# Order of GpSimd's and VectorE's work in an attention and graph layer kernel, with x reloaded in other steps

## The edit

In step 5 of each head but the last, GpSimd waits until VectorE has made its second copies (`packs_ready`), takes the row tile, then its own second set of copies, which stood in step 4 ahead of the row tile. VectorE keeps a weighed row in the step of its weighing, ahead of `pack`, and not at the start of the next step; in the last head it stays at the start of the next step. The table `LATER` is empty, so no row is weighed at another step. In the last head the four parts of x are loaded again in steps 12, 14, 16 and 18, in the order of their use and each with its own semaphore, and not in steps 6, 8, 10 and 12.

```diff
+    LATER = {}
+    def weigh_step(r):
+        return ROW_STEP[r] + TO_WEIGH + LATER.get(r, 0)
+    def kept_at(g):
+        return [r for r in range(RT) if weigh_step(r) + (weigh_step(r) >= ST * (H - 1)) == g]
...
-                    if h == H - 1 and s in (6, 8, 10, 12):
-                        part = slice((s - 6) // 2 * TB, (s - 4) // 2 * TB)
+                    if h == H - 1 and s in (12, 14, 16, 18):
+                        b = GROUPS[(s - 12) // 2]
                         sp.wait_ge(scores_ready, (H - 1) * ST)
-                        sp.dma_start(x2[:, part, :], x_rows[:, part, :]).then_inc(x_again, 16)
+                        sp.dma_start(x2[:, b * TB:(b + 1) * TB, :], x_rows[:, b * TB:(b + 1) * TB, :])\
+                            .then_inc(x_again[b], 16)
...
+                    if h < H - 1 and s == 5:
+                        pool.wait_ge(packs_ready, 2 * h + 4)
                     for r in rows_at(n, TO_LOW):
                         row_low(r)
                     if s < ST and pool_step(s):
                         pool.wait_ge(hi_done, n + 1)
                         g_.tensor_tensor(prob_lo(n), prob(s), prob_hi(n), ALU.subtract).then_inc(lo_pool, 1)
-                    if h < H - 1 and s in (2, 4):
-                        pack_second(h + 1, s // 2 - 1)
+                    if h < H - 1 and s in (2, 5):
+                        pack_second(h + 1, s // 5)
...
-                    for r in rows_at(n, TO_KEEP):
+                    for r in kept_at(n) if last else ():
                         keep_row(r)
...
                         evacuate(h - 1, NCB - 1)
+                    for r in kept_at(n) if not last else ():
+                        keep_row(r)
...
-                        if out_index(s - 1) == 0:
-                            dve.wait_ge(x_again, 64)
+                        if out_index(s - 1) % TB == 0:
+                            dve.wait_ge(x_again[GROUPS[out_index(s - 1) // TB]], 16)
```

More of the change, by code:

```diff
@@ L10 @@
 FIRST_COLS = 5
-TO_EXP, TO_HI, TO_LOW, TO_TURN_HI, TO_TURN_LO, TO_WEIGH, TO_KEEP = 1, 2, 3, 3, 4, 7, 8
+TO_EXP, TO_HI, TO_LOW, TO_TURN_HI, TO_TURN_LO, TO_WEIGH = 1, 2, 3, 3, 4, 7
 OUT_STEP = 16
@@ L108, in rows_at, with weighed_at @@
         return [r for r in range(RT) if ROW_STEP[r] + stage == g]
+    LATER = {}
+    def weigh_step(r):
+        return ROW_STEP[r] + TO_WEIGH + LATER.get(r, 0)
+    def weighed_at(g):
+        return [r for r in range(RT) if weigh_step(r) == g]
+    def kept_at(g):
+        return [r for r in range(RT) if weigh_step(r) + (weigh_step(r) >= ST * (H - 1)) == g]
     USES = sorted([(row_step(h, t, ST), "row", h, t) for h in range(H) for t in STREAMED]
@@ L339, in adj_preln_kernel @@
         resident_stored = sem("resident_stored")
-        x_again = sem("x_again")
+        x_again = [sem(f"x_again{b}") for b in range(NB)]
         out_stored = sem("out_stored")
@@ L901, in keep_row @@
                 h, t = r // NR, r % NR
-                bank, _ = row_bank(ROW_STEP[r] + TO_WEIGH)
+                bank, _ = row_bank(weigh_step(r))
                 dve.wait_ge(row_weighed, r + 1)
@@ L1201, in weigh_row @@
             def weigh_row(r):
-                bank, col_block = row_bank(ROW_STEP[r] + TO_WEIGH)
+                bank, col_block = row_bank(weigh_step(r))
                 par = r // NR % 2
@@ L1346, in _ @@
                         scores(h, s, 1)
-                    for r in rows_at(n, TO_WEIGH):
+                    for r in weighed_at(n):
                         weigh_row(r)
```

## The program it belongs to

```python
h = jnp.maximum(_layernorm(x, axis=-1), 0.0)
# layer 0, with eye the identity and adj1 = maximum(adj, eye)
q = einsum('nd,hdk->hnk', h, Wqs); k = einsum('nd,hdk->hnk', h, Wks); v = einsum('nd,hdk->hnk', h, Wvs)
scores = einsum('hqk,hmk->hqm', q, k) * 64 ** -0.5 + 0.01 * eye - 1e16 * (1.0 - adj1)
x = x + einsum('hqm,hmk,hko->qo', softmax(scores, axis=-1), v, Wo)
# layer 1
h = jnp.maximum(_layernorm(x, axis=-1), 0.0)
dis = (adj.sum(axis=1) + 1e-8) ** -0.5
x = x + ((dis[:, None] * adj * dis[None, :]) @ h) @ W.T + b
```

## Baseline

| | |
|---|---|
| time, median of 3 runs | 846.44 us (846.38 to 848.89) |
| the profiled execution: time, span | 841.5 us, 839.8 us |
| TensorE busy | 734.7 us (87%) |
| VectorE busy | 651.5 us (78%) |
| ScalarE busy | 593.6 us (71%) |
| GpSimd busy | 509.1 us (61%) |
| chain that ended last | PE 59%, DVE 15%, POOL 9%, issue 6%, DMA 5%, ACT 4% |

### Its profile

The page is one execution under the profiler, slowest core; times in us unless marked ns, Lnnn a source line. Parts: engine busy times, 40 slices in busy tenths (PEclk is TensorE's granted clock), DMA queues, the critical chain, the costliest instruction groups (busy, mean ns, idle before and its releaser), DMA issues.

```text
span 839.8 us, 22584 instructions
## 1 busy us (share of the span) xinstructions
PE 734.7 (87%) x9486; PEld 471.8 (56%) x9572; DVE 651.5 (78%) x1212; ACT 593.6 (71%) x558; POOL 509.1 (61%) x275
## 2 busy tenths in 40 slices
PE   2568889988988999899989998999899988589898
PEld 2334456555655665566547655665566655566455
DVE  7897888888788888878887879887887877565702
ACT  5876678777876887678767976886788988444310
POOL 1101776678568766866687668667867878833200
PEclk9768999999999999999999999999999999899999
DMA  9997679999987899789979996998899999882002
GB/s 282 389 425 284 174 176 189 197 158 180 197 189 169 163 204 198 157 161 205 203 152 188 192 200 153 179 210 177 167 212 224 210 233 218 189 152 50 1 26 76
DMA packets 332197, 157.59 MB, mean 188 GB/s; under 512 B 308288, under 2 KB 317376, under 8 KB 330048
## 3 DMA queue, kind: packets, MB, share of 16 engines
q1 hardware_dynamic: 332096, 156.14, 85.4%
HBM read 70.65 MB, written 14.16 MB: 101 GB/s over the span
## 4 chain that ended last, share of the span: by engine, by line
PE 59%; DVE 15%; POOL 9%; issue 6%; DMA 5%; ACT 4%; SPq 2%; DVEq 0%; POOLq 0%; ACTq 0%
PE aux_ps L1163 5%; PE aux_ps L1144 5%; POOL work L555 5%; PE aux_ps L1174 5%; DMA work<-work 4%; DVE work L888 4%; PE scores_ps L1247 4%; PE scores_ps L1248 4%; PE aux_ps L1178 4%; PE aux_ps L1316 3%; PE acc_ps L1216 3%; PE acc_ps L1214 3%; PE acc_ps L1215 3%; PE scores_ps L1249 3%; PE acc_ps L1270 2%
## 5 line engine op out<-in xcount | busy, mean ns | idle before, releaser
L555 POOL TENSOR_TENSOR work<-work 128x1024 f16<-128x1024 f32 x128 | 272.0, 2145 | 30.6 <-DMA work<-work 28.9
L592 POOL TENSOR_TENSOR work<-work 128x1024 f16<-128x1024 f32 x64 | 154.4, 2412 | 134.8 <-ACT work L712 134.7
L708 ACT ACTIVATE work<-scores_ps 128x1024 f32<-128x1024 f32 x128 | 130.5, 1020 | 124.3 <-PE scores_ps L1249 113.2
L871 DVE CUSTOM_DVE_ANT_0 aux_ps<-aux_ps,masks 128x1024 f32<-128x1024 f32 x120 | 147.0, 1232 | 53.3 <-PE aux_ps L1163 52.9
L888 DVE CUSTOM_DVE_ANT_0 work<-aux_ps,masks 128x1024 f32<-128x1024 f32 x128 | 156.0, 1219 | 20.5 <-POOL work L555 12.1
L712 ACT ACTIVATE work<-work 128x1024 f16<-128x1024 f32 x128 | 135.3, 1057 | 11.6
L1270 PE MATMUL acc_ps<-values,work 128*128 128x65 f16 x1024 | 122.6, 195 | 14.3 <-DVE head_out L911 7.4
L636 ACT ACTIVATE work<-work,row_shift 128x2048 f32<-128x2048 f32 x64 | 127.2, 1987 | 0.0
L1274 PE MATMUL acc_ps<-values,work 128*128 128x65 f16 x1024 | 122.9, 197 | 0.0
L1272 PE MATMUL acc_ps<-values,work 128*128 128x64 f16 x1024 | 122.3, 194 | 0.0
L1270 PEld LDWEIGHTS acc_ps<-values,work 128*128 128x128 f16 x1024 | 98.4, 100 | 41.4 <-issue 13.6
(11 more groups left out here) (168 smaller groups left out, 1438.1 us busy)
## 6 DMA issues: line engine op xcount, KB each, us to landing
masks<-mask_rows SPq DMA_DIRECT2D x83, 512.0 KB, 4.3
work<-in_adj_dram SPq DMA_DIRECT2D x16, 1024.0 KB, 8.6
mask_rows<-packs SPq DMA_DIRECT2D x8, 512.0 KB, 6.8
mask_rows<-masks SPq DMA_DIRECT2D x8, 512.0 KB, 5.8
heads_kept<-head_out SPq DMA_DIRECT2D x28, 128.0 KB, 4.2
work<-work SPq DMA_TRANSPOSE x192, 4.3
work<-in_x_dram SPq DMA_DIRECT2D x4, 512.0 KB, 5.4
packs<-in_x_dram SPq DMA_DIRECT2D x4, 512.0 KB, 4.5
```

What stands on the lines that cost most here:

```text
L555: g_.tensor_tensor(row_lo_sb[:, cols], row_prob(r)[:, cols], row_hi_sb(r)[:, cols], ALU.subtract).then_inc(row_lo, 1)
L592: g_.tensor_tensor(prob_lo(n), prob(s), prob_hi(n), ALU.subtract).then_inc(lo_pool, 1)
L871: v.tensor_tensor_reduce(out=aux_flat(n), in0=aux_flat(n), in1=rows[:, half * HALF:(half + 1) * HALF], scale=1.0, scalar=-3e38, op0=ALU.ad ...
```

## On the chip

The edit saved 0.64% of the run time.

The changed kernel takes 843.74 us (median of 20 runs, 833.86 to 848.25) against 847.08 us for the kernel before (20 runs, 841.13 to 851.11). That is 3.3 us less. The ratio, taken over the fast runs alone (five of the changed kernel's twenty, over 1.5% above its fastest, are left out as slow), is 0.9936 with a 95% interval of 0.9913 to 0.9960, about 5 us less. So the change is worth 3 to 5 us, and the forecast was 16 us.

The account below looks back on a forecast made before the run. With TensorE 87% busy, the prediction held that a change pays only where TensorE stands behind another engine. It summed 846.4 - 12.6 (steps 4 to 6) - 3.7 (step 2) = 830 us, range 820 to 841 us.

Parts of the forecast that it names:

- VectorE's copies and the row drain get about 2 us sooner: Steps 4 to 6 of each head: GpSimd waiting for VectorE's copies shortens both chains to the row drain by some 2.0 us.
- GpSimd's copies end near 356.4 us, which caps the gain at 1.8 us per head: Steps 4 to 6: TensorE needs GpSimd's copies for the next head's maxima, started at 358.24 us, so at most 1.8 us gained.
- the forecast's 12.6 us: Steps 4 to 6: the gain of 1.8 us per head, taken over seven heads.
- Step 2: I count half of 7.4 us: Step 2: TensorE's six waits for a kept row behind VectorE's copies, 7.4 us, nearly all go; half counted, 3.7 us.
- The reload of x: I count nothing: Last head: reloading x later moves 2 MB by a few steps, a microsecond or two either way at most; counted as nothing.
- The strongest way to the other side: the maxima wait for the copies: Step 5: next head's maxima wait for GpSimd's late copies, 0.9 us lost per head, 849 us; slower by over 0.3%: 0.05.

## Afterwards

### Why the prediction was wrong

The forecast was 16 us less; 3 to 5 us less was measured. The main cause is the wait for GpSimd's copies: moved behind the row tile in step 5, they end after TensorE wants to start the next head's column maxima, and TensorE waits 19.6 us for them in seven heads, 2.8 us in each. From the exponential of step 5 to that of step 8 the seven heads got 9.3 us longer in sum (122.3 to 131.6 us). That is TensorE's clock, which falls to half behind the wait: five heads took 18.6 to 19.9 us, where the one head that waited as long and kept its full clock took 17.1 us. Before, one head in the trace (18.9 us) was caught so, and five took 17.3 us. With GpSimd's copies cut to half their columns in six heads, the kernel ran 25.6 us faster, 815.8 against 841.4 us, and the clock held in those heads. (In this run, and in those told of below with one part of the change alone, plain copies stand for the DMA transposes, in the kernel timed and in the one it is compared with.)

**"VectorE's copies and the row drain get about 2 us sooner": right in mechanism.** Without GpSimd's copies beside them, two of VectorE's three copies fell from 1.17 to 0.42 us; the row tile started 2.2 us sooner and the row drain 1.5 us.

**"GpSimd's copies end near 356.4 us, which caps the gain at 1.8 us per head": the step that failed.** The cap was the right one, its size was not. The copies ended at 357.9 us and the maxima started 0.17 us sooner, not 1.8 us. Two terms were mis-sized. The wait for VectorE's copies is 1.23 us and not 0.5 us, since the first of these copies runs beside GpSimd's low part (the fp16 remainder of the probabilities) and takes 0.92 us, as it already did before the change. And GpSimd's first copy takes 2.04 us and not 1.05 us: it now runs beside VectorE's low part (353.6 to 354.8 us), which has both inputs in SBUF. The Trainium skill's GPSIMD Engine Reference, "Key points", says that GpSimd shares its SBUF interfaces with VectorE and contends with VectorE's instructions that have two SBUF inputs. The trace agrees, 2.04 us beside such a one and 1.04 us for the copy behind it, beside a drain and a cast that read PSUM. With the order of GpSimd's work in step 5 as the only change, a head whose clock held won 0.36 us, 17.31 to 16.95 us, and not 1.8 us.

**No term for the clock: left out.** TensorE idles before and after, and its clock falls before and after. In the kernel before, the idle time comes in two pieces, 2.4 us ahead of step 6's rows and 1.7 us ahead of step 7. The clock mostly falls behind the first, and then it costs nothing, because the slower TensorE only uses up the second wait: with plain copies the kernel before had 0.57 of full speed for 4 us in a head that still took its 17.3 us, and no second wait in it. The change leaves 0.8 us of the first and puts 2.8 us in one piece right ahead of step 7, behind which TensorE alone sets the pace. There the half clock costs 2.7 us per head (19.8 against 17.1 us). An estimate from these rows: with six heads at 17.1 us and the first at its 16.5 us, the stretch would have been 119 us, 3 us less than before. So the wrong cap took some 9 of the forecast's 12.6 us, and the clock another 12 us. The Trainium skill's TensorE: Matmul & The Clock Gate, "What's actually happening", has the gate at 1.2 or 2.4 GHz by TensorE's recent activity, judged at times that are not tied to the kernel's start. The levels of 0.50 and 1.00 agree with it, and the heads that were spared after the same 2.8 us wait fit it.

**"Step 2: I count half of 7.4 us": mis-sized, to the low side.** All of it came. The forecast took half of TensorE's wait for the kept row because VectorE has little idle time there. But the exponentials of steps 2 to 4 lie 1.2 us closer in each of six heads, 7.5 us in all seven: VectorE does the same work in another order, and only TensorE had been waiting for that order. With rows kept sooner as the only change the kernel fell from 836.2 to 827.6 us.

**"The reload of x: I count nothing": slightly low.** From the last head's exponential of step 1 to the end it is 187.4 us where it was 190.3 us. With plain copies the new reload gave 183.5 to 185.1 us and the old one 186.3 to 188.3 us, one execution each, but alone it changed no time that can be measured (836.8 against 836.2 us).

**"The strongest way to the other side: the maxima wait for the copies" (849 us): the mechanism came true, in all seven heads.** It was the case against, with 5% for a slower kernel. Its price of 0.9 us per head was not worked out from the half tile of 2.13 us that it names; the trace has 1.3 us per head (9.3 us over seven), and that by the clock, which it does not speak of. The kernel before already showed the slowing beside the other engine (VectorE's first copy at 0.92 us, a GpSimd copy of the first head at 1.84 us). The rows kept sooner and the last head covered the loss up: that the kernel still got 3 to 5 us faster is no merit of GpSimd's new order.

Open: the parts add up in each trace, but not the net. With plain copies the whole change is 5 us slower than the kernel before, with DMA transposes 3 to 5 us faster. The transposes thus cost the kernel before about 12 us and the changed one about 1 us, while the profiled executions have 5.7 and 6.1 us. In the traces the last head's steps favour the changed kernel by about 2 us (61.5 us from the exponential of step 1 to that of step 15 before, 59.7 us after, 57.9 us in both on plain copies), and steps 14 to 16 of the heads go against it by 3.6 us. The rest was not traced; the profiled execution of the kernel before was one of its fastest, and so was that of the changed kernel with plain copies (837.3 us for a median of 841.4 us). Nor was it found why the clock stays at half for longer, 19.8 against 18.5 us per head, when rows are kept sooner and GpSimd's order is changed, both at once.

### What to carry to other kernels

Work moved out from between two waits does not go away: find the next engine that waits for it, and add up its queue there with the durations that its new neighbours give it, not the old ones. Idle time ahead of a stretch in which TensorE sets the pace costs itself and then the halved clock; idle time ahead of a stretch paced by another engine may cost nothing, as long as TensorE has another wait there to use up. A change of several parts should be timed part by part: here one part alone was 8.6 us faster and the whole was 5.2 us slower, both against the kernel before with plain copies for the DMA transposes.

### What the runs showed of the hardware

A GpSimd copy of 64 x 1024 fp16 took 1.04 us beside VectorE instructions that read PSUM and 2.04 us beside a VectorE subtraction with both inputs in SBUF. The copy of half the columns took 0.61 us and 1.60 us in the same places, so the neighbour of 1.22 us added 1.0 us at both sizes. The same VectorE copy took 0.42 us while GpSimd was idle and 1.17 us beside GpSimd copies. A wait of 2.8 us ahead of step 7 was followed by 3 to 7 us at half clock in 5 of 7 heads of the changed kernel; with a wait of 1.5 us it was followed by none in the six heads that had it. A half clock of 3.4 us behind an earlier wait of 2.4 us did not lengthen the head in three heads of the kernel before with plain copies: in them TensorE's next wait, 1.66 us in other heads, was gone.
